# Attention probabilities moved between two SBUF layouts: one contiguous 4 KB piece per row instead of eight of 512 B

## The diff under test

Both tiles get the index of the 32-key block within its group of four (`t` in `blocks`, which tells the destination's partitions) or the index of the 32-query block (`a` in `pt`) as their outermost free dimension, ahead of the eight groups `c`. What one transfer takes from a partition, and what it writes to one, is then 1024 contiguous floats (4 KB) instead of eight pieces of 128 floats (512 B). The number of transfers (16 in a quarter), their bytes (128 KB), partitions and order stay. VectorE's turning writes its blocks of 32 at other strides, and TensorE reads `pt` with a stride of 4 KB instead of 512 B between runs of 32 floats.

```diff
--- before.py
+++ after.py
@@ -108,8 +108,8 @@
         ks = sb("k_heads", [P, 2, T])
         vst = sb("v_pixels", [P, PAIRS, NC8, P])
         probs = [sb(f"probs{i}", [P, T]) for i in range(3)]
-        blocks = [sb(f"probs_blocks{i}", [P, NB, 2, 2, QUAD]) for i in range(3)]
-        pt = [sb(f"probs_t{i}", [P, NC8, 4, 2, 2 * QUAD]) for i in range(2)]
+        blocks = [sb(f"probs_blocks{i}", [P, 4, NB // 4, 2, 2, QUAD]) for i in range(3)]
+        pt = [sb(f"probs_t{i}", [P, 4, NC8, 2, 2 * QUAD]) for i in range(2)]
         o_sum = sb("o_sum", [P, 2, 256])
         o_hi = sb("o_hi", [P, 2, 256], F32R)
         ident = sb("ident", [P, P])
@@ -178,7 +178,7 @@
 
         OUTPUT = [halves[0], slice(3 * 256, T), slice(HALF, 3 * 256)]
         FIRST_W = [("k", 0), ("q", 0), ("v", 0), ("v", 1)]
-        raw = blocks[0][:].rearrange("p j h b i -> p (j h b i)").rearrange("p (c t) -> p c t", c=KC)
+        raw = blocks[0][:].rearrange("p t c h b i -> p (t c h b i)").rearrange("p (c t) -> p c t", c=KC)
 
         def hi_count(layer, half, c):
 
@@ -190,7 +190,7 @@
 
         def first_w(n):
 
-            return pt[0][:].rearrange("p c a h i -> p (c a h i)")[:, n * BANK:(n + 1) * BANK].rearrange("p (k m) -> p k m", k=KC)
+            return pt[0][:].rearrange("p a c h i -> p (a c h i)")[:, n * BANK:(n + 1) * BANK].rearrange("p (k m) -> p k m", k=KC)
 
         def w_tile(kind, pair, part):
 
@@ -220,7 +220,7 @@
             if u < 4 * SHUFFLED:
                 return probs[u % 3][:]
             g = layer * QUARTERS + u // 4
-            return blocks[g % 3][:].rearrange("p j h b i -> p (j h b i)")[:, u % 4 * T:(u % 4 + 1) * T]
+            return blocks[g % 3][:].rearrange("p t c h b i -> p (t c h b i)")[:, u % 4 * T:(u % 4 + 1) * T]
 
         def turned_slot(layer, u):
             return ps_s[(2 * layer * STEPS + u + 1) % SLOTS]
@@ -231,7 +231,7 @@
         def turned_place(u, half):
 
             b, h = u // 2 % 2, u % 2
-            return pt[u // 4 % 2][:, 4 * half:4 * half + 4, :, h, b * QUAD:(b + 1) * QUAD]
+            return pt[u // 4 % 2][:, :, 4 * half:4 * half + 4, h, b * QUAD:(b + 1) * QUAD].rearrange("p a c i -> p c a i")
 
         def quarter_cols(quarter):
 
@@ -262,8 +262,8 @@
                     sp.wait_ge(pt_used, max(g - 1, g // QUARTERS * QUARTERS))
                 for a in range(4):
                     for to in range(4):
-                        sp.dma_start(pt[g % 2][to * QUAD:(to + 1) * QUAD, :, a, :, :].rearrange("p c h i -> p c (h i)"),
-                                     blocks[g % 3][a * QUAD:(a + 1) * QUAD, to:NB:4, :, :, :].rearrange("p j h b i -> p j (h b i)")).then_inc(landed[g % 2], 16)
+                        sp.dma_start(pt[g % 2][to * QUAD:(to + 1) * QUAD, a].rearrange("p c h i -> p (c h i)"),
+                                     blocks[g % 3][a * QUAD:(a + 1) * QUAD, to].rearrange("p c h b i -> p (c h b i)")).then_inc(landed[g % 2], 16)
 
             for layer in range(LAYERS):
                 for n in range(SHUFFLED):
@@ -372,7 +372,7 @@
                 out = start_small(layer, key)
                 for c in range(NC8):
                     for h in range(2):
-                        last = nc.tensor.matmul(out[h * D:(h + 1) * D, 0:256], vst[:, p, c, h * D:(h + 1) * D], pt[quarter % 2][:, c, :, h, :].rearrange("p a (b i) -> p b a i", b=2),
+                        last = nc.tensor.matmul(out[h * D:(h + 1) * D, 0:256], vst[:, p, c, h * D:(h + 1) * D], pt[quarter % 2][:, :, c, h, :].rearrange("p a (b i) -> p b a i", b=2),
                                                 start=c == 0, stop=c == NC8 - 1)
                 last.then_inc(to_act, 1)
 
@@ -584,7 +584,7 @@
 
                     dve.wait_ge(landed[(g - 3) % 2], landings(g - 3))
                 dve.wait_ge(probs_ready, 2 * layer * STEPS + u + 1)
-                done = nc.vector.transpose(blocks[g % 3][:, :, u % 2, u // 2 % 2, :], probs_of(layer, u).rearrange("p (j i) -> p j i", i=QUAD))
+                done = nc.vector.transpose(blocks[g % 3][:, :, :, u % 2, u // 2 % 2, :].rearrange("p t c i -> p c t i"), probs_of(layer, u).rearrange("p (c t i) -> p c t i", t=4, i=QUAD))
                 if u % 4 == 3:
                     done.then_inc(blocks_ready, 1)
 
```

## The program it belongs to

```python
# layer 0 (layer 1: the same without the norm, residual out + x)
xn = _group_norm(x2, gn_w, gn_b)
qkv = jnp.einsum('oc,bct->bot', qkv_w, xn) + qkv_b[None, :, None]
qkv = qkv.reshape(b * n_heads, 3 * ch, t)
q, k, v = (qkv[:, :ch], qkv[:, ch:2 * ch], qkv[:, 2 * ch:])
weight = jnp.einsum('bct,bcs->bts', q * scale, k * scale)
weight = jax.nn.softmax(weight.astype(jnp.float32), axis=-1)
a = jnp.einsum('bts,bcs->bct', weight, v)
h = jnp.einsum('oc,bct->bot', proj_w, a.reshape(b, c, t)) + proj_b[None, :, None]
out = (x2 + h).reshape(b, c, *spatial) / np.sqrt(2.0)
```

## The kernel as it stood

| | |
|---|---|
| time, median of 3 runs | 497.46 us (497.08 to 528.92) |
| the profiled execution's own time | 498.23 us |
| its span, slowest core (core 6) | 496.5 us |
| spans of cores 0 to 7 | 491.1, 494.3, 493.3, 492.4, 494.1, 489.8, 496.5, 490.1 us |
| granted clock, cores 0 to 7 | 0.996, 0.986, 0.991, 0.989, 0.987, 0.996, 0.989, 0.996 |
| TensorE (matmuls) busy, core 6 | 448.8 us, 90% |
| VectorE busy, core 6 | 371.8 us, 75% |
| ScalarE, GpSimd busy, core 6 | 252.0 us, 221.4 us |
| attention times v (L375), TensorE | 120.0 us in 1024 matmuls |
| turning in blocks (L587), VectorE | 146.9 us in 120 instructions, 1224 ns each |

### One profiled run, no edit

The page is one execution under the profiler, slowest core; times in us unless marked ns, Lnnn a source line. Parts: engine busy times, 40 slices in busy tenths (PEclk is TensorE's granted clock), DMA queues, the critical chain, the costliest instruction groups (busy, mean ns, idle before and its releaser), DMA issues. The chain is left out here.

```text
span 496.5 us, 8504 instructions; the slowest of 8 cores (489.8 to 496.5 us)
## 1 busy us (share of the span) xinstructions
PE 448.8 (90%) x2756; PEld 294.0 (59%) x2756; DVE 371.8 (75%) x496; ACT 252.0 (51%) x437; POOL 221.4 (45%) x211
## 2 busy tenths in 40 slices
PE   0289999999999999987899999999999999997995
PEld 0257767665565565544677776666656556554584
DVE  3675776888888885889275477688888888589942
ACT  1435565555545554545244456654554555445554
POOL 1452454545535552654332245455554454245521
PEclk9999999999999999989799999999999999999999
DMA  8500599999998999999800048999798787578873
GB/s 197 100 1 1 97 181 182 184 213 171 211 186 194 153 214 176 192 179 200 159 2 0 1 95 183 176 223 203 181 200 176 174 184 177 118 176 182 189 180 117
DMA packets 139691, 76.08 MB, mean 153 GB/s; under 512 B 10112, under 2 KB 134016, under 8 KB 139648
## 3 DMA queue, kind: packets, MB, share of 16 engines
q1 hardware_dynamic: 135904, 68.73, 65.8%
q10 hardware_dynamic: 3744, 6.82, 9.2%
HBM read 10.51 MB, written 2.10 MB: 25 GB/s over the span
## 5 line engine op out<-in xcount | busy, mean ns | idle before, releaser
L750 POOL TENSOR_SCALAR probs<-probs,row_inv 128x1024 f32<-128x1024 f32 x120 | 135.1, 1126 | 207.3 <-POOLq L749 108.9
L571 DVE TENSOR_REDUCE neg_max<-ps_scores 128x1 f32<-128x1024 f32 x128 | 155.1, 1213 | 80.5 <-DVEq L570 80.0
L454 ACT ACTIVATE probs<-ps_scores,neg_max 128x1024 f32<-128x1024 f32 x120 | 134.2, 1119 | 135.5 <-ACTq L450 135.0
L587 DVE STREAM_TRANSPOSE probs_blocks<-probs 128x1024 f32<-128x1024 f32 x120 | 146.9, 1224 | 0.0
L344 PE MATMUL ps_scores<-k_heads,q_heads 64*128 64x512 f32 x512 | 128.4, 620 | 14.4 <-ACT probs L454 7.4
L375 PE MATMUL ps_small<-probs_t,v_pixels 128*64 128x256 f32 x1024 | 120.0, 389 | 4.9 <-issue 4.0
L375 PEld LDWEIGHTS ps_small<-probs_t,v_pixels 128*64 128x64 f32 x1024 | 74.8, 139 | 40.7 <-issue 7.7
L344 PEld LDWEIGHTS ps_scores<-k_heads,q_heads 64*128 64x128 f32 x512 | 44.5, 187 | 65.3 <-issue 46.4
L390 PEld LDWEIGHTS ps_small<-o_hi,w_o 128*128 128x128 f32 x256 | 43.8, 190 | 40.0 <-issue 40.0
L390 PE MATMUL ps_small<-o_hi,w_o 128*128 128x256 f32 x256 | 61.8, 306 | 1.2 <-PEq L284 1.2
L312 PE MATMUL ps_small<-xs,w_k 128*128 128x512 f32 x192 | 50.3, 411 | 6.8 <-DVE xs L669 6.1
(11 more groups left out here) (64 smaller groups left out, 240.5 us busy)
## 6 DMA issues: line engine op xcount, KB each, us to landing
probs_t<-probs_blocks SPq DMA_DIRECT2D x480, 128.0 KB, 3.5
w_stage<-w ACTq DMA_DIRECT2D x26, 256.0 KB, 5.5
acc<-x SPq DMA_DIRECT2D x8, 256.0 KB, 6.2
probs_t<-w SPq DMA_DIRECT2D x4, 256.0 KB, 9.2
y<-acc SPq DMA_DIRECT2D x4, 256.0 KB, 2.5
y<-acc SPq DMA_DIRECT2D x8, 128.0 KB, 1.9
w_stage<-w SPq DMA_DIRECT2D x2, 256.0 KB, 6.0
bias<-b SPq DMA_DIRECT2D x1, 12.0 KB, 8.0
```

The costliest lines, as they stand in the source:

```text
L454: nc.scalar.activation(probs_of(layer, u), ps_s[n % SLOTS][:], ACT.Exp, bias=neg_max[:, u % 2:u % 2 + 1], accum_out=row_sum[:, u % 2:u % 2 ...
L571: nc.vector.tensor_reduce(neg_max[:, u % 2:u % 2 + 1], ps_s[(2 * layer * STEPS + u) % SLOTS][:], AX_X, ALU.max, negate=True).then_inc(max_ ...
L587: done = nc.vector.transpose(blocks[g % 3][:, :, u % 2, u // 2 % 2, :], probs_of(layer, u).rearrange("p (j i) -> p j i", i=QUAD))
L750: nc.gpsimd.tensor_scalar(probs_of(layer, u), probs_of(layer, u), row_inv[:, u % 8:u % 8 + 1], 1.0, ALU.mult, ALU.mult).then_inc(probs_rea ...
```

## A guess before measuring

TensorE was taken as the bound, with transfers beside it; early landings would end all cores near core 5, at 487 to 490 us of span, plus 1.7 as device time. Predicted 491.0 us, range 487.0 to 497.5.

## On the chip

New time over old: 0.9966, so close to no change.

The changed kernel takes 496.31 us (median of 10), the kernel before 498.28 us in the same comparison: a ratio of 0.9966, 95% interval 0.9951 to 0.9981. It is faster, by 2 us, where 6.5 us were forecast. One of the ten executions of the changed kernel took 525.36 us, with four cores at clocks of 0.91 to 0.97, and it and two such executions of the kernel before (528.92 and 570.03 us) are left out of the ratio. The profiled execution took 495.4 us. Its spans, cores 0 to 7, are 489.2, 489.6, 488.8, 489.6, 493.7, 487.8, 488.6 and 493.7 us, with granted clocks of 0.999, 0.996, 0.999, 0.996, 0.985, 1.000, 0.999 and 0.984. In this execution six cores did end where the forecast put them all (487 to 490 us); cores 4 and 7 did not. In each of the other eight that count three to eight cores ended above 490 us, and not always the same ones.

The account below looks back on a forecast made before the run.

Parts of the forecast that it names:

- TensorE bounds the kernel: Where the change acts, TensorE is busy 449 of 496.5 us in fixed order; transfers run beside it with little room.
- all cores end near core 5: If landings come early everywhere, every core spans 487 to 490 us; core 5 had 489.8, core 6 496.5.
- the waits for the exponential: Other waits varying among cores; reason to take 491 us, given spans of 487 to 490 and 1.7 more as device time.
- core 6's wait and clock loss: End of layer 0: a 3.40 us wait for landings, then 2.9 us of clock lost in the attention product.
- The 11.8 us ahead of the line of the attention product: TensorE's standing ahead of L375 on core 6 with no releaser, read as waits for landings; core 5 only 3.2 us.
- Nine tenths or more through most slices: How busy the DMA engines are, so transfers have little room; the main queue takes 65.8% of 16 engines' span.
- SyncE issues without a gap: 51 transfers in 38.7 us, 0.76 each; a quarter needs about 12 us of issue, then 3.5 to land.
- the slow side of the prediction: 4 KB strides slow turning or TensorE's reads: 5% on L375 about 498 us, 10% on each about 505; slower: chance 0.05.
- the slow product behind the 3.40 us wait: Attention product on core 6, end of layer 0: 6.52 us against 3.67 on core 5, read as 2.9 us of clock.

## Looking back

### Why the prediction was right in direction and wrong in size

The prediction forecast a gain of 6.5 us (497.46 to 491.0); measured were 2 us (498.28 to 496.31, ratio 0.9966, interval 0.9951 to 0.9981).

- **Right: TensorE bounds the kernel, and what this change can win are waits for landings.** Turning (1224 ns before, 1223 after) and attention product (379 ns) kept their times at the new strides. Core 6, the slowest before with 496.5 us, had a wait of 3.40 us for landings at the end of layer 0 and a drop of the clock behind it. In the profiled execution of the changed kernel the same core waits 1.0 us in all ahead of the products and spans 488.6 us. Which core is slowest changes from execution to execution, so this shows what such a core gains and not what the kernel gains.
- **The step that failed: with early landings "all cores end near core 5", the fastest one (489.8 us).** The metric is the slowest of eight cores, and a second cause lifts single cores to nearly the same height. Two times in each layer TensorE waits 1.85 us for the exponential while it has nothing else to do. On some cores the granted clock then drops to half for 3.41 us, up to 1.7 us lost each time. The prediction named the waits for the exponential, as something that varies among cores, but only as a reason to take 491 from its 488.7 to 491.7 us. The waits are 7.4 us on every core; it is the drops behind them that vary. In the changed kernel's profiled execution core 7 has four such drops, no wait for landings at all, and spans 493.7 us; core 5 has none of them and spans 487.8. Over the nine executions of the changed kernel that count, the slowest core had 493.6 to 495.5 us at clocks of 0.980 to 0.986. The cores of the kernel before showed it already: core 1 spanned 494.3 us with no wait for landings and 6.9 us at most lost to the clock. With that core untouched, that execution could gain no more than 496.5 less 494.3, 2.2 us.
- **The main cause of the small outcome, shown by runs.** With each of those idle stretches filled by twelve unneeded matmuls the changed kernel took 493.83 us (ratio to before 0.9896). The filling leaves waits of 0.41 us, and behind none of them, on any core of the three kernels with it (96 waits), was there a drop; of 96 waits of 1.85 us in the three without it, 30 were followed by one. With the stretches left and the transfers cut to an eighth of their bytes the changed kernel took 496.25 us (ratio 0.9941, interval 0.9917 to 0.9965, which overlaps that of the change alone), as the change alone (496.31). What holds the changed kernel at 496 us are the clock drops behind waits for the exponential, not its transfers. With the stretches filled in both layouts the change is worth 4.8 us (498.66 to 493.83), not far from the forecast; without, 2 us.
- **A second reason: the two delays hide each other.** A core that loses time to a clock drop reaches the attention product later and can find its data landed, as cores 1 and 3 of the kernel before did, with two drops each in layer 0 and no wait there; one that doesn't lose time waits for them. It is no strict rule: core 4 had two drops and still waited 2.0 us. Filling the stretches in the kernel before moved its waits for landings from 0 to 4.0 us a core up to 1.6 to 5.1 us and left its time unchanged (498.66 against 499.13 us, ratio 0.9992, interval 0.9972 to 1.0011). So the forecast took core 6's wait and clock loss off the kernel's time as if nothing stood behind them.
- **Three readings and a sum that were off.** The 11.8 us ahead of the line of the attention product were taken as TensorE's standing; they add matmuls and the weight loads that overlap them. TensorE's own waits there were 4.0 us on core 6 and 0.7 on core 5. The forecast was taken from spans, so the error did not reach it. "Nine tenths or more through most slices" holds for 17 of the 40 slices of the DMA engines. "SyncE issues without a gap" came from a row that merges 51 transfers; SyncE stood 2.9 us within it, at the waits between quarters. And the slow side of the prediction, 10% on both the product and the turning, would be 12.0 and 14.7 us; its 505 us hold hardly more than the product's part (497 and 12 less 5).
- **The transfers sped up less than their packets fell.** Eight times fewer packets for the same bytes took the main queue's share from 65.8% to 59.1%, the landing from 3.5 to 3.0 us: 38 to 39 ns for 512 B became 273 to 283 ns for 4096 B. Issue on SyncE fell from 585 to 507 ns at least (median on core 6 from 618 to 592), 0.4 us for the 16 transfers of a quarter. Around the end of layer 0, where the longest waits stand, the median landing on core 6 went from 5.4 to 3.7 us. That was enough: 0 to 4.0 us of waits on the eight cores became 0 to 1.5.
- **Clock after a wait.** The prediction took the slow product behind the 3.40 us wait as a cost in clock, and the trace bears it out: a wait of TensorE can be paid twice. With the stretches filled in the changed kernel core 3 waited 2.26 us for landings, and then a product of 3.67 us took 5.36. It need not be: with them filled in the kernel before, core 3 waited 2.51 us and its product took 3.67. The Trainium skill, page "TensorE: Matmul & The Clock Gate", section "HAM oscillation — how this bites in real kernels", tells of waits for DMA after which TensorE starts cold; the trace agrees on the cores with a drop, and here the waits for ScalarE do the same.

Open: why the same wait of 1.85 us brings a drop on one core and not on another in the same execution, and how much of the gain comes from shorter issue and how much from shorter packets; the two were not tried apart.

### What to carry to other kernels

Before you take a wait off the slowest core, split the span of every core into work, clock loss and waits: the metric is a maximum, and what the other cores lose to another cause is the new floor. Where TensorE runs dry for a microsecond or two at a fixed place and the clock falls behind it, try giving it work there, even useless work: it was worth more here on top of the change (2.5 us by the times, 3.5 by the ratios) than the change of layout alone (2 us), and nothing before the change, when transfers still came late. Going from contiguous pieces of 512 B to pieces of 4 KB between SBUF and SBUF saved about a tenth of the packets' time here, not a multiple.

### What the runs showed of the hardware that was not expected

- Twelve added matmuls on TensorE at each of four places made the changed kernel 0.7% faster (ratios to before 0.9896 and 0.9966): a wait of 0.41 us was followed by no drop at the four places on any of eight cores, one of 1.85 us was, on four of eight cores of the changed kernel's profiled execution at least once (9 of its 32 waits).
- A SyncE transfer instruction that describes 32 pieces of 4 KB still holds its queue for 507 ns at least, one of 256 pieces of 512 B for 585 ns: by these two points nearly all of it is a cost per instruction (an estimate: 78 ns for 224 more pieces, 0.35 ns each). With an eighth of the bytes in the same 32 pieces it is 507 ns too.
- The size of a packet alone does not set its time: one of 512 B took 38 to 39 ns in the mean in the kernel before (queue at 65.8%) and 29 to 30 ns in the changed kernel with an eighth of the bytes (14.4%).
